# Attention and routed experts: the output projection over two pairs at once, and two neighbouring tokens in each partition

## The chip, the cores and the metric

The kernel runs on one core of a Trainium2 chip. The metric is device time in microseconds (us) of one execution, inputs and outputs in device memory. The engines of the core are TensorE (PE, with its weight loads as PEld), VectorE (DVE), ScalarE (ACT), GpSimd (POOL) and SyncE (SP, which here only issues transfers); they run side by side and wait for each other through semaphores.

## What is computed

`x` and the context are 128 sequences of 64 tokens with 128 values each, float32. First a cross attention with 16 heads of 64, causal, added to `x`; then a layer norm and eight experts, of which each token takes two:

```python
z   = layernorm(x)
q, k, v = z @ Wq, ctx @ Wk, ctx @ Wv            # 128 -> 1024 = 16 heads x 64
p   = softmax(mask(q k^T / 8))                  # 64 x 64 for each sequence and head, causal
x   = x + heads(p v) @ Wo + bo                  # 1024 -> 128: the output projection
y   = layernorm(layernorm(x))                   # the second one with gain and bias
w   = top-2 of softmax(y @ rW + rb), made to sum to 1
out = layernorm(x) + x  +  sum over two experts of w * (gelu(y @ W1[e] + b1[e]) @ W2[e] + b2[e])
```

The mask of the inputs is empty, so only the causal rule hides keys.

## The kernel before

**Stages.** A first stage does the attention and sends each normed token to the slots of its two experts in device memory; a second stage takes the slots in 71 tiles of 256 tokens, runs the experts and scatters the results; a tail adds them to `xs` and stores. `xs` holds all of `x` on chip for the whole kernel.

**Pairs, groups, turns.** Two sequences make a pair of 128 tokens, one token to each partition (`x_t`, L132). Four pairs make a group, and there are 16 groups; `group(g)` stands once in the program of each engine and loops over its four pairs with i = 0 to 3 (here: turns). Groups 0, 1 and 15 are written out, the others are loops of the hardware. The work of TensorE on the five PSUM banks of a ring goes in units with names: `P` the transposes of `z` and of the context, `K` the products for queries and keys (128x256), `V` for values (128x512), `T` the transposes of the probabilities of the pair before, `O` its attention products, `RZ`, `RL` and `RX` the routing of the group before. The list `ORDER` fixes their sequence, and every engine waits by counting units.

**One turn on TensorE** (L1062 to L1099): `P` in turns 0 and 2, first value half, score products (L1023), output projection of pair n-2 (`project`, L997: eight f32 products that hold `oT` as weights and move `wo_s`, into `o_ps`), then key and query units with the `T` halves between them, in turn 2 the transposes of `zrow` (`r_transposes`, L932, which wait for GpSimd), in turn 3 the routing ranks, the second value half, the attention products.

**One turn on VectorE** (L1442 to L1499): in turns 0 and 2 first `in_l` of the `P` unit, then the two halves of the scores (maximum, shift), then `add_attention` (L1247: `xs` of pair n-2 plus `o_ps`), in turn 1 the statistics of the finished group (L1469, the last of them `ve`), in turn 3 the routing behind the ranks (`route_c`), then the two normalising halves (sum, reciprocal, product). In turn 2 `route_b` and in turn 3 `route_a` stand ahead of the scores.

**ScalarE** does the exponentials and copies every unit of the ring out of PSUM, in the order of its list; `heads_unit` (L756) writes `oT` of one pair. **GpSimd** waits in turn 1 for the statistics (`x1_centre`, L576), then normalises, sends two of the scatters to the slots, waits for their landing and writes `zrow` (`z2_rows`, L586). **SyncE** loads one group of the context and of `x` ahead (`load_next`, L411) and stores the result at the end (`store`, L462).

## Time and profile before

| | |
|---|---|
| runs, median | 923.05 us (921.37 to 924.0, three runs) |
| profiled execution, own time | 928.75 us |
| its span, first to last instruction | 927.0 us |
| busy: TensorE, its weight loads, VectorE, ScalarE, GpSimd | 92%, 81%, 80%, 66%, 55% |
| mean granted clock of TensorE | 0.969 |
| attention stage | to about 695 us |

The profiler's page gives busy times, a chain of work that ended last, and groups of instructions; the trace behind it can be asked for single instructions in order of time. A view called a timeline has the start, the duration, the engine, the line, the operation and what it writes and reads; in brackets stands the time that the engine was idle before it and what ended that. Matmul records overlap, since they are pipelined: one starts before the one before it has ended. An f32 product of two f32 operands shows as two records with a weight load each.

### The profile page before, as it was taken

What the parts mean: (1) busy time and instruction counts of PE and PEld (TensorE: products, weight loads), DVE (VectorE), ACT (ScalarE), POOL (GpSimd) and SP (SyncE); (2) the same over time, 40 slices, a digit from 0 to 9 for tenths busy, and PEclk for the clock granted to TensorE, in tenths of its full rate; (3) what the DMA queues carried; (4) which work ended last, traced back from release to release, by engine and by line L of the source; (5) the groups of instructions that cost most, each with busy time, mean ns of one, the idle gap of its engine ahead of it and who ended that gap; (6) DMA issues with size and microseconds to landing.
All of it is one profiled execution on the core that took longest, in us unless ns stands there. A gap on an engine that the chain in (4) does not pass through costs nothing.

```text
span 927.0 us, 36120 instructions
## 1 busy us (share of the span) xinstructions
PE 850.5 (92%) x13368; PEld 747.4 (81%) x13368; DVE 739.3 (80%) x2238; ACT 607.2 (66%) x1317; POOL 505.9 (55%) x601
## 2 busy tenths in 40 slices
PE   8999899999999999999999999999878878888870
PEld 6889798888988898888888898899767767776750
DVE  5897789898988889898987989897958875656774
ACT  5576667776777677767767777667636545545663
POOL 3732545364645536374644536464436777777761
PEclk9899899999999999999999999999979999998995
DMA  9200101010010101011010101000012443336766
GB/s 289 54 25 3 40 12 41 6 40 22 29 34 11 40 6 40 9 42 32 14 37 9 40 6 40 16 24 15 11 47 70 125 116 98 99 96 178 223 194 215
DMA packets 55670, 56.71 MB, mean 61 GB/s; under 512 B 7336, under 2 KB 48594, under 8 KB 55602
## 3 DMA queue, kind: packets, MB, share of 16 engines
q1 hardware_dynamic: 46651, 37.94, 14.7%
q0 software_dynamic: 8640, 17.84, 5.7%
q8 instruction: 35, 0.57, 0.3%
q14 instruction: 34, 0.27, 0.1%
q10 hardware_dynamic: 310, 0.08, 0.0%
HBM read 32.62 MB, written 23.23 MB: 60 GB/s over the span
## 4 chain that ended last, share of the span: by engine, by line
PE 63%; DVE 10%; issue 10%; ACT 7%; POOL 6%; DMA 2%; DVEq 1%; ACTq 0%; SPq 0%; POOLq 0%
PE bank L1007 12%; PE bank L892 9%; PE bank L896 9%; PE bank L893 8%; PE bank L1023 7%; PE bank L992 6%; POOL mixed L694 5%; PE bank L975 5%; ACT kf L718 2%; ACT pT L746 2%; PE bank L945 2%; PE bank L920 1%; PE bank L1150 1%; DVE xs L1587 1%; DMA mixed<-kf,ix_i 1%
## 5 line engine op out<-in xcount | busy, mean ns | idle before, releaser
L892 PE MATMUL bank<-in_h,Ah 128*128 128x256 f32 x654 | 208.3, 319 | 17.2 <-DVE Al L1546 17.0
L765 ACT ACTIVATE pr<-pr 128x512 f32<-128x512 f32 x128 | 80.8, 631 | 190.9 <-DVE pr L1258 190.9
L694 POOL DMA_INDIRECT mixed<-kf,ix_i x142 | 143.9, 1013 | 46.5 <-issue 37.7
L718 ACT ACTIVATE kf<-bank 128x512 f32<-128x512 f32 x256 | 157.1, 614 | 2.5 <-PE bank L896 1.6
L892 PEld LDWEIGHTS bank<-in_h,Ah 128*128 128x128 f32 x654 | 125.2, 191 | 25.1 <-DVE Al L1546 21.6
L896 PE MATMUL bank<-in_h,Al 128*128 128x256 f32 x512 | 144.6, 282 | 0.0
L893 PE MATMUL bank<-in_l,Ah 128*128 128x256 f32 x512 | 144.4, 282 | 0.0
L605 POOL DMA_INDIRECT slots<-zrow,slot_ix x120 | 122.8, 1024 | 31.1 <-issue 21.8
L540 POOL TENSOR_TENSOR idle_p<-half 128x1 f32<-128x1 f32 x114 | 39.3, 345 | 180.1 <-DVE slot_ix L1349 156.4
L1007 PE MATMUL bank<-wo_s,oT 128*128 128x128 f32 x1024 | 133.8, 285 | 2.4 <-ACT oT L760 2.4
L1268 DVE TENSOR_TENSOR pr<-pr,ri 128x512 f32<-128x512 f32 x128 | 127.5, 996 | 4.4
L1007 PEld LDWEIGHTS bank<-wo_s,oT 128*128 128x128 f32 x1024 | 121.5, 195 | 6.9 <-ACT oT L760 2.7
L1256 DVE TENSOR_REDUCE mx<-bank 128x8 f32<-128x512 f32 x128 | 87.5, 683 | 21.7 <-PE bank L1023 21.5
L545 POOL TENSOR_TENSOR rs<-ve,half 128x4 f32<-128x4 f32 (+1 forms) x32 | 43.5, 1361 | 108.6 <-DVE ve L1197 79.6
L893 PEld LDWEIGHTS bank<-in_l,Ah 128*128 128x128 f32 x512 | 97.9, 191 | 0.0
L896 PEld LDWEIGHTS bank<-in_h,Al 128*128 128x128 f32 x512 | 97.1, 190 | 0.0
L1150 PE MATMUL bank<-kf,pr 128*128 128x128 f32 x568 | 84.5, 293 | 13.0 <-ACT pr L843 12.9
L1258 DVE TENSOR_TENSOR pr<-bank,mx 128x512 f32<-128x512 f32 x128 | 88.5, 692 | 4.4
L1150 PEld LDWEIGHTS bank<-kf,pr 128*128 128x128 f32 x568 | 70.8, 196 | 24.2 <-ACT pr L843 19.3
L1023 PEld LDWEIGHTS bank<-kf 64*64 64x64 f32 x4096 | 68.6, 138 | 24.3 <-issue 24.3
L1264 DVE TENSOR_REDUCE sm<-pr 128x8 f32<-128x512 f32 x128 | 86.5, 676 | 0.0
L992 PEld LDWEIGHTS bank<-pT,vf 64*64 64x64 f32 x4096 | 66.3, 136 | 19.2 <-issue 18.2
(190 smaller groups left out, 1922.7 us busy)
## 6 DMA issues: line engine op xcount, KB each, us to landing
kf<-slots SPq DMA_DIRECT2D x71, 130.0 KB, 2.2
kf<-mixed SPq DMA_DIRECT2D x12, 512.0 KB, 5.0
xs<-in_x_dram SPq DMA_DIRECT2D x16, 256.0 KB
c_in<-in_ctx_dram SPq DMA_DIRECT2D x16, 256.0 KB, 3.0
out_dram<-xs SPq DMA_DIRECT2D x16, 256.0 KB
mixed<-kf,ix_i POOLq DMA_INDIRECT x142
vf<-mixed SPq DMA_DIRECT2D x4, 512.0 KB, 4.4
slots<-zrow,slot_ix POOLq DMA_INDIRECT x120
```

The source lines that it names most:

```text
L605: pool.indirect_dma_start(out=slots, out_offset=bass.IndirectOffsetOnAxis(ap=ix[:, k, t:t + 1], axis=0), in_=rows[:, t, :], in_offset=None ...
L694: pool.indirect_dma_start(out=mixed, out_offset=bass.IndirectOffsetOnAxis(ap=ix_i[buf][:, j:j + 1], axis=0), in_=y_sb[buf][:, j, :], in_of ...
L718: act.activation(kfs[par][:, 2 * u:2 * u + 2, :], ring[gr.bank(name)].rearrange("p (h t) -> p h t", h=2), ACT.Copy).then_inc(act_ev, 1)
L892: pe.matmul(ps, lh, rh, start=True, stop=False)
L893: pe.matmul(ps, lh, rl, start=False, stop=False)
L896: return pe.matmul(ps, ll, rh, start=False, stop=True)
L992: last = pe.matmul(into[b][place, S * j:S * j + S], vf[par][seq, 2 * j + h2, :], pT[seq, j, 64 * (h2 ^ b):64 * (h2 ^ b) + 64], start=True, ...
L1007: last = pe.matmul(o_ps[:, 0:D], oT[:, j, :], wo_s[:, j, :], start=(j == 0), stop=(j == H // 2 - 1))
L1023: last = pe.matmul(s_ps[b][place, S * j:S * j + S], kfs[par][dims, j, toks], kfs[par][dims, H // 2 + j, toks], start=False, stop=True, ski ...
L1150: last = pe.matmul(into[:, j, :], hid[deep][:, c, j * P:(j + 1) * P], w_f[deep][:, c * D:(c + 1) * D], start=False, stop=(c == FC - 1), sk ...
L1258: dve.tensor_tensor(by_seq(par, t), src, mx[:, par, hs].unsqueeze(2).to_broadcast([P, 8, S]), ALU.subtract).then_inc(shifted, 1)
L1268: dve.tensor_tensor(by_seq(par, t), by_seq(par, t), ri[:, par, hs].unsqueeze(2).to_broadcast([P, 8, S]), ALU.mult).then_inc(probs, 1)
```

## The change

**Tokens.** `x_t`, `c_t` and `out_t` now put two neighbouring tokens into each partition: a block of 256 tokens (two pairs) is 128 partitions with 2 x 128 values, 1 KB in one piece. Column block 2m + t of `xs` then holds every second token of block m, and no longer pair 2m + t. The copies of the transposed input into `in_h` and `in_l` put the tokens back in order (written with a stride of two), so that everything behind them sees pairs as before.

**Projection.** `oT` holds two pairs. In turns 1 and 3 `project_two` makes eight products that hold `wo_s` as weights and move 256 columns of `oT`, for the two pairs that are done, into `turned_ps` (values by tokens). ScalarE copies that to `oD` (`turned_copy`), and TensorE turns it back with two transposes that take every second token (`project_back`), so that the rows match `xs`. VectorE adds both pairs in one instruction (`add_two`). Turns 0 and 2 have no projection. The last two pairs are projected together at the end (`project_last`), in the old form, with 16 products.

On VectorE the sum stands now behind the normalising halves, and the statistics of turn 1 behind the sum. On ScalarE, in turns 1 and 3, the second exponential and `turned_copy` come ahead of the first key copy.

```diff
-    x_t = x.rearrange("(n two) s d -> (two s) n d", two=2)
+    x_t = x.rearrange("b s d -> (b s) d").rearrange("(m p t) d -> p m (t d)", p=P, t=2)
...
-                act.activation(in_h[par][:, :, :], ps.rearrange("p (w t) -> p w t", w=2), ACT.Copy).then_inc(act_ev, 1)
+                act.activation(in_order(in_h[par]), as_read(ps), ACT.Copy).then_inc(act_ev, 1)
...
+            def turned_copy(m):
+
+                act.wait_ge(prj_ps, m)
+                act.activation(oD[:, :], turned_ps, ACT.Copy).then_inc(prj_ok, 1)
...
-                for j in range(H // 2):
-                    last = pe.matmul(o_ps[:, 0:D], oT[:, j, :], wo_s[:, j, :], start=(j == 0), stop=(j == H // 2 - 1))
-                last.then_inc(att_ps, 1)
+                for j in range(H // 2):
+                    last = pe.matmul(turned_ps, wo_s[:, j, :], oT[:, j, :], start=(j == 0), stop=(j == H // 2 - 1))
+                last.then_inc(prj_ps, 1)
+
+            def project_back(n, m, first=False):
+
+                pe.wait_ge(prj_ok, m)
+                if not first:
+                    pe.wait_ge(att_ok, n)
+                for t in range(2):
+                    last = pe.transpose(rows_ps[:, t * P:(t + 1) * P], oD[:, :].rearrange("p (q t) -> p t q", t=2)[:, t, :], ident[:, :])
+                last.then_inc(att_ps, 2)
...
-                    if not (first and i < 2):
-                        project(n - 2, gr.done(f"O{i - 1}1", 0) if i else kept.done("O31", 0))
+                    projects = i % 2 == 1 and not (first and i == 1)
+                    if projects:
+                        project_two(gr.done(f"O{i - 1}1", 0), first=first)
...
+                    if projects:
+                        project_back(n - 3, 2 * g + i // 2, first=first)
...
+            def add_two(n):
+                dve.wait_ge(att_ps, n + 2)
+                two = xs[:, bass.ds(n, 2), :]
+                dve.tensor_tensor(two, rows_ps.rearrange("p (t d) -> p t d", d=D), two, ALU.add).then_inc(att_ok, 2)
...
-                    if not (first and i < 2):
-                        if i == 2:
-                            dve.wait_ge(bo_ok, g + 1)
-                        add_attention(n - 2)
-                    if i == 1 and not first:
-                        dve.wait_ge(att_ok, GP * g)
-                        norm_stats(lambda t: xs[:, r * GP + t, :], norm[1], s1_ok, r)
-                        twice_normed(r)
...
                     normalize_half(n, par, 0)
                     normalize_half(n, par, 1)
+                    if i % 2 == 1 and not (first and i == 1):
+                        if i == 3:
+                            dve.wait_ge(bo_ok, g + 1)
+                        add_two(n - 3)
+                    if i == 1 and not first:
+                        dve.wait_ge(att_ok, GP * g)
+                        norm_stats(lambda t: xs[:, r * GP + t, :], norm[1], s1_ok, r)
+                        twice_normed(r)
```

What this does to the order of VectorE in turn 1, before, from the shift of the second half of the scores on (`bank` is PSUM; `sm`, `ri` and `pr` belong to a normalising half, `st`, `mv` and `ve` to the statistics):

```order
L1258 TENSOR_TENSOR pr<-bank,mx 128x8x64
L1249 TENSOR_TENSOR xs<-bank,xs 128x128
L1186 BN_STATS st<-xs 128x6 x4
L1189 MEMSET idle 128x1
L1191 BN_AGGR mv<-st 128x2 x4
L1193 TENSOR_SCALAR ve<-mv 128x4
L1197 TENSOR_SCALAR ve<-mv 128x4
L1264 TENSOR_REDUCE sm<-pr 128x8
L1266 RECIPROCAL ri<-sm 128x8
L1268 TENSOR_TENSOR pr<-pr,ri 128x8x64
```

and after, from the same shift on, with the first normalising half shown and the second left out:

```order
L1304 TENSOR_TENSOR pr<-bank,mx 128x8x64
L1310 TENSOR_REDUCE sm<-pr 128x8
L1312 RECIPROCAL ri<-sm 128x8
L1314 TENSOR_TENSOR pr<-pr,ri 128x8x64
...
L1295 TENSOR_TENSOR xs<-bank,xs 128x256
L1231 BN_STATS st<-xs 128x6 x4
L1234 MEMSET idle 128x1
L1236 BN_AGGR mv<-st 128x2 x4
L1238 TENSOR_SCALAR ve<-mv 128x4
L1242 TENSOR_SCALAR ve<-mv 128x4
```

The attention sum, twice as wide, and the six lines of statistics moved from ahead of the normalising halves to behind them.

TensorE in turn 3, before, from the score products to the first `T` half (the three rows of a key product stand twice in each unit):

```order
L1023 MATMUL bank<-kf 64x64 x32
L1007 MATMUL bank<-wo_s,oT 128x128 x8
L892 MATMUL bank<-in_h,Ah 128x256
L893 MATMUL bank<-in_l,Ah 128x256
L896 MATMUL bank<-in_h,Al 128x256
...
L975 MATMUL bank<-ident,pr 128x128 x4
```

and after:

```order
L1066 MATMUL bank<-kf 64x64 x32
L1030 MATMUL bank<-oT,wo_s 128x256 x8
L917 MATMUL bank<-in_h,Ah 128x256
L918 MATMUL bank<-in_l,Ah 128x256
L921 MATMUL bank<-in_h,Al 128x256
...
L1000 MATMUL bank<-ident,pr 128x128 x4
L1039 MATMUL bank<-ident,oD 128x128 x2
```

The eight products are wider, and two transposes of `oD` follow the first `T` half; in turns 0 and 2 the row of L1007 is gone and nothing stands in its place.

## Rows read from the trace of the kernel before

**Rows 1.** Page, busy us, share of the span and instructions of each engine.

```profile
PE 850.5 (92%) x13368; PEld 747.4 (81%) x13368; DVE 739.3 (80%) x2238; ACT 607.2 (66%) x1317; POOL 505.9 (55%) x601
```

**Rows 2.** Chain that ended last, a steady group: start us, us, what.

```profile
404.15 1.12 PE bank L1023 x64
...
414.05 1.12 PE bank L1023 x64
...
425.12 1.09 PE bank L1023 x64
...
445.36 1.13 PE bank L1023 x64
```

**Rows 3.** Timeline of VectorE, the same group: start us, us, then the instruction.

```profile
405.58 0.69 DVE L1256 TENSOR_REDUCE mx<-bank 128x8 f32<-128x512 f32 x1 [0.95 <-PE bank L1023]
...
408.23 0.28 DVE L1249 TENSOR_TENSOR xs<-bank,xs 128x128 f32 x1
...
410.08 0.17 DVE L1197 TENSOR_SCALAR ve<-mv 128x4 f32<-128x4 f32 x1
...
412.66 0.98 DVE L1268 TENSOR_TENSOR pr<-pr,ri 128x512 f32<-128x512 f32 x1
413.56 0.17 DVE L1318 TENSOR_REDUCE rq<-rt 128x4 f32<-128x32 f32 x1
...
416.16 0.68 DVE L1256 TENSOR_REDUCE mx<-bank 128x8 f32<-128x512 f32 x1
...
430.72 0.19 DVE L1338 TENSOR_TENSOR rt<-bank,next_slot 128x32 f32<-128x32 f32 x1 [0.44 <-PE bank L965]
...
437.65 0.68 DVE L1256 TENSOR_REDUCE mx<-bank 128x8 f32<-128x512 f32 x1
```

**Rows 4.** Timeline of GpSimd, the same group.

```profile
410.40 1.67 POOL L545 TENSOR_TENSOR rs<-ve,half 128x8 f32<-128x8 f32 x1 [4.59 <-DVE ve L1197]
...
417.97 1.03 POOL L554 TENSOR_TENSOR zrow<-xp,rs 128x512 f32<-128x512 f32 x1 [1.49 <-DMA slots<-zrow,slot_ix]
```

**Rows 5.** Timeline of TensorE, the same group, and one row of group 2.

```profile
405.20 2.05 PE L1007 MATMUL bank<-wo_s,oT 128*128 128x128 f32 x16
407.00 0.36 PE L892 MATMUL bank<-in_h,Ah 128*128 128x256 f32 x1
...
410.81 0.40 PE L892 MATMUL bank<-Vh,in_h 128*128 128x512 f32 x1
...
411.28 0.39 PE L896 MATMUL bank<-Vh,in_l 128*128 128x512 f32 x1
...
419.30 0.60 PE L929 MATMUL bank<-ident,zrow 128*128 128x128 f32 x4
...
423.25 1.06 PE L945 MATMUL bank<-rW_g,z2T 128*128 128x8 f32 x8
...
102.36 0.68 PE L920 MATMUL bank<-ident,z 128*128 128x128 f32 x2 [2.94 <-issue]
```

**Rows 6.** Waits from 100 to 680 us: us in total, times, longest us.

```profile
PEld bank L896 <- ACT pT L746: 6.0, 13, 2.1
```

**Rows 7.** Matmul records by tile, all of the span: ns min/median/max, first and last start.

```profile
L1007 PE MATMUL bank<-wo_s,oT x1024: 274/275/582, 42.0 to 694.2; 128*128 128x128 f32 x171
...
L892 PE MATMUL bank<-in_h,Ah x654: 277/284/579, 11.5 to 897.9; 128*128 128x256 f32 x164
...
L892 PE MATMUL bank<-Vh,in_h x128: 392/476/776, 17.7 to 677.8; 128*128 128x512 f32 x128
```

**Rows 8.** The same view, ScalarE's copy of the input.

```profile
L711 ACT ACTIVATE in_h<-bank x32: 597/672/675, 10.1 to 642.4; 128x512 fp32r<-128x512 f32 x32
```

**Rows 9.** Waits of SyncE's queue, all of the span.

```profile
SPq L414 <- PE bank L923: 538.6, 14, 41.7
...
SPq L138 <- DMA out_dram<-xs: 1.9, 1, 1.9
```

**Rows 10.** Stretch, us, busy us (x) of PE, PEld, DVE, ACT, POOL, PEclk, DMA, GB/s.

```profile
101.40:108.20 6.80, 5.84 (x78) 4.98 (x79) 3.39 (x13) 0.63 (x2) 4.40 (x7) 0.50 0.33 99
```

More of the change, by code:

```diff
@@ L130, in xattn_ffn_kernel @@
     assert S == 64 and D == P and H == 16 and E == 8 and FC == 2 and NG == 16
-    x_t = x.rearrange("(n two) s d -> (two s) n d", two=2)
-    c_t = ctx_in.rearrange("(n two) s d -> (two s) n d", two=2)
-    out_t = out.rearrange("(n two) s d -> (two s) n d", two=2)
+    x_t = x.rearrange("b s d -> (b s) d").rearrange("(m p t) d -> p m (t d)", p=P, t=2)
+    c_t = ctx_in.rearrange("b s d -> (b s) d").rearrange("(m p t) d -> p m (t d)", p=P, t=2)
+    out_t = out.rearrange("b s d -> (b s) d").rearrange("(m p t) d -> p m (t d)", p=P, t=2)
     CONSTS = 7 + 2 * E + 4 + 3
@@ L157, in xattn_ffn_kernel @@
         wo_s = sb("wo_s", [P, H // 2, D])
-        oT = sb("oT", [P, H // 2, P])
+        oT = sb("oT", [P, H // 2, 2 * P])
+        oD = sb("oD", [P, 2 * P])
         w1_raw = sb("w1_raw", [P, E, HF])
@@ L308, in xattn_ffn_kernel @@
         att_ps = sem("att_ps")
+        prj_ps, prj_ok = sem("prj_ps"), sem("prj_ok")
         att_ok = sem("att_ok")
@@ L346, in xattn_ffn_kernel, with twos @@
         block = es.enter_context(nc.Block())
+        def twos(rows):
+            return rows.rearrange("p (m t) d -> p m (t d)", t=2)
         def aligned_loop(engine, first, end):
@@ L355, in xattn_ffn_kernel, with as_read, in_order @@
         assert DONE <= ADD_FROM and len(ADD_AT) == FG and NT == 71
+        def as_read(ps):
+            return ps.rearrange("p (w t q) -> p w t q", w=2, t=2)
+        def in_order(t):
+            return t[:, :, :].rearrange("p w (q t) -> p w t q", t=2)
         def by_seq(par, b):
@@ L782, in group @@
                     seeds = not (last and i == GP - 1)
-                    if keyed:
-                        key_unit(gr, f"K{i}0")
-                    exp_half(n, par, 1)
+                    if i % 2 == 1 and not (first and i == 1):
+                        exp_half(n, par, 1)
+                        turned_copy(2 * g + i // 2)
+                        if keyed:
+                            key_unit(gr, f"K{i}0")
+                    else:
+                        if keyed:
+                            key_unit(gr, f"K{i}0")
+                        exp_half(n, par, 1)
                     if not (first and i == 0):
@@ L995, in attend, with project_two @@
                                 last.then_inc(unit, 1)
-            def project(n, taken):
+            def project_two(taken, first=False):
                 pe.wait_ge(act_ev, taken)
-                if isinstance(n, int) and n == 0:
+                if first:
                     pe.wait_ge(ld_w[3], 16)
@@ L1003, in project, with project_last @@
                     pe.wait_ge(w1_ok, 3)
-                else:
-                    pe.wait_ge(att_ok, n)
-                for j in range(H // 2):
-                    last = pe.matmul(o_ps[:, 0:D], oT[:, j, :], wo_s[:, j, :], start=(j == 0), stop=(j == H // 2 - 1))
-                last.then_inc(att_ps, 1)
+                for j in range(H // 2):
[4 more added lines that the diff above has]
+                if not first:
+                    pe.wait_ge(att_ok, n)
+                for t in range(2):
+                    last = pe.transpose(rows_ps[:, t * P:(t + 1) * P], oD[:, :].rearrange("p (q t) -> p t q", t=2)[:, t, :], ident[:, :])
+                last.then_inc(att_ps, 2)
+            def project_last(taken):
+                pe.wait_ge(act_ev, taken)
+                pe.wait_ge(att_ok, NP - 2)
+                for t in range(2):
+                    for j in range(H // 2):
+                        last = pe.matmul(rows_ps[:, t * P:(t + 1) * P],
+                                         oT[:, j, :].rearrange("p (q t) -> p t q", t=2)[:, t, :], wo_s[:, j, :],
+                                         start=(j == 0), stop=(j == H // 2 - 1))
+                last.then_inc(att_ps, 2)
             def scores_ready(n, i, keys):
@@ L1114, in _ @@
             group(NG - 1, last=True)
-            project(NP - 2, group_of(NG - 1, last=True).done("O31", 0))
             for t in range(2):
@@ L1119, in _ @@
             attend(tail, 0, 1)
-            project(NP - 1, tail.done("O01", 0))
+            project_last(tail.done("O01", 0))
             def rows_t(s, deep):
@@ L1243, in input_unit @@
                 dve.wait_ge(act_ev, gr.done(name, 0))
-                dve.tensor_tensor(in_l[par][:, :, :], ring[gr.bank(name)].rearrange("p (w t) -> p w t", w=2),
-                                  in_h[par][:, :, :].bitcast(F32), ALU.subtract).then_inc(dve_ev, 1)
-            def add_attention(n):
-                dve.wait_ge(att_ps, n + 1)
-                dve.tensor_tensor(xs[:, n, :], o_ps[:, 0:D], xs[:, n, :], ALU.add).then_inc(att_ok, 1)
+                dve.tensor_tensor(in_order(in_l[par]), as_read(ring[gr.bank(name)]),
+                                  in_order(in_h[par]).bitcast(F32), ALU.subtract).then_inc(dve_ev, 1)
+            def add_two(n):
+                dve.wait_ge(att_ps, n + 2)
+                two = xs[:, bass.ds(n, 2), :]
+                dve.tensor_tensor(two, rows_ps.rearrange("p (t d) -> p t d", d=D), two, ALU.add).then_inc(att_ok, 2)
             def shift_half(n, par, t):
@@ L1475, in group @@
                     normalize_half(n, par, 1)
+                    if i % 2 == 1 and not (first and i == 1):
+                        if i == 3:
[5 more added lines that the diff above has]
+                        twice_normed(r)
                     if last and i == 0:
```

21 lines of the change are left out of this document (11 added, 10 removed).

## The prediction

> **What bounds the kernel now.** I read the busy shares first, then the chain of waits through one steady group, then VectorE, GpSimd and ScalarE at the places where that chain could pass to them. TensorE is busy 92% of the span, VectorE 80% [rows 1], and the chain that ended last goes through one TensorE piece after another in the steady groups [rows 2]. So TensorE is the bound there, and what it issues counts one for one. That does not yet mean that work taken from TensorE is time gained: the reader should see how far the other engines are ahead, place by place.
>
> I call the four pairs of a group its turns 0 to 3 (the variable i) and cut them where the score products (L1023) start. In the group shown turn 1 starts at 404.15, turn 2 at 414.05, turn 3 at 425.12, and turn 1 of the next group at 445.36 [rows 2]: turns 1 and 2 take 20.97 us, turns 3 and 0 take 20.24, a group 41.21.
>
> Three hand-overs have almost no slack. (a) Turn 2: GpSimd has `zrow` ready at 417.97 + 1.03 = 419.00, and TensorE transposes it (L929) at 419.30 [rows 4, 5]. What GpSimd does before is one series that starts when VectorE delivers the statistics of the finished group (`ve`, 410.08 + 0.17 = 410.25), after an idle of 4.59 us [rows 3, 4]. (b) At the last value product ahead of the attention products TensorE waits for ScalarE's `pT`, 13 times [rows 6]; ScalarE works in order behind the exponentials, and these behind VectorE's shifted scores. (c) Turn 3: VectorE waits for the routing ranks from TensorE until 430.72 and then works without a gap until the shift of turn 0 at 437.65 [rows 3].
>
> **The output projection** leaves turns 0 and 2 and doubles in turns 1 and 3. Now it is 16 matmul records per pair with a weight load each (an f32 product shows as two records), from 405.20 until the key product at 407.00: 1.80 us [rows 5]. Afterwards it is 16 records per two pairs, each with 256 moving columns. No such record exists here, so I bound it. From below: in a run, a record with 128 columns takes (2.05 - 0.28) / 15 = 0.118 us and one with 8 columns (1.06 - 0.28) / 7 = 0.111, if its last one trails as long [rows 5, 7]. At 128 columns something other than the columns sets the pace; if that held at 256, the block would take 16 x 0.118 = 1.9 us. From above: an f32 record of 128 columns lasts 275 ns (582 at most), a key record of 256 columns 284 (579 at most), a value record of 512 columns 476 [rows 7]. An f32 record behaves as if each column counted twice, so 256 f32 columns should go like the 512 of the value products, which start (411.28 - 410.81) / 2 = 0.235 apart [rows 5]: 16 x 0.235 = 3.8 us. I take 3.8, since the durations agree at the median and at the slowest.
>
> The Trainium skill, "TensorE: Matmul & The Clock Gate", section "LDWEIGHTS (loading the stationary operand)", has a weight load cost its columns at 1.2 GHz, 107 ns for 128; the pace of 0.111 agrees, and by this rule alone the block would be the 1.9 us. But the Trainium skill's "FP8 and Floating Point Precision", section "TensorE Precision Notes", has true FP32 take four passes through the array; an estimate from that is 8 x 4 x 256 columns at 2.4 GHz, 3.4 us, near the upper end.
>
> Added behind it are two transposes; four take 0.60 us with the tail of the last [rows 5], so 0.2 us. A projecting turn gets 3.8 - 1.8 + 0.2 = 2.2 us more TensorE work, the other turns 1.8 us less. On TensorE alone that is 0.4 us lost per two pairs.
>
> **Turns 0 and 2 don't get their 1.8 us back.** Without the projection TensorE only reaches ScalarE's copies earlier and waits there (b). What turn 2 can gain is VectorE's delay: its shift starts at 416.16, 2.11 us after the scores began, against 1.43 in turn 1, where it waits for them (405.58) [rows 2, 3]. That is 0.7 us. Just ahead of that shift VectorE makes `in_l`, which the key product needs; the projection covered that wait, now it is bare, inside the same 0.7.
>
> **Turns 1 and 2: the statistics come later.** The attention sum, now of two pairs, and the statistics behind it stand after both normalising halves of VectorE. These run from 410.25 to 413.56, 3.3 us, 0.3 of it in an instruction of 0.98 instead of 0.69 that runs beside GpSimd's work [rows 3]; I take 3.0. The sum grows from 0.28 to about 0.42 (0.69 is what 512 elements take) [rows 3]. So `ve` comes 3.15 us later after the start of turn 1, and with it GpSimd's series: its two scatters and the wait for their landing, 1.49 us [rows 4], stand inside, so nothing in it runs ahead. `zrow` was ready 14.85 us after the start of turn 1 and will be at 18.0; the transposes follow 0.3 behind, at 18.3. Left alone TensorE would be there at 15.15 + 2.2 - 1.8 + 0.2 = 15.75: a bare stall of 2.5 us in each group. From L929 to the next scores it is 425.12 - 419.30 = 5.82 us. Turns 1 and 2 take 18.3 + 5.82 = 24.1 instead of 20.97: **+3.1 us**, and the same if the projection cost 2 us less.
>
> **Turns 3 and 0: the ranks come later.** They stand behind the longer projection: 430.72 - 425.12 + 2.2 = 7.8 us after the start of turn 3. From there VectorE needs 437.65 - 430.72 = 6.93 us to turn 0's shift, and the sum of two pairs (0.42), whose forerunner ran inside the wait for the ranks, now stands behind it: 15.15. From the shift to the next scores it is 445.36 - 437.65 = 7.71 [rows 2, 3]. Together 22.86 instead of 20.24: **+2.6 us**.
>
> ScalarE's added copy of 128x256 takes at most the 0.67 of one of 128x512 (L711 [rows 8]), in turns where it waits for VectorE anyway; I take 0, and 0.1 us a turn as the end. The strided `in_h` and `in_l` copies may cost nothing or up to double their 0.67 to 0.69 us [rows 3, 8]; only turn 0's `in_l` would show, 0 to +9 us in all. I take 0.
>
> **The packets.** SyncE spends 538.6 us waiting for TensorE to free the context buffer [rows 9], so the steady loads are hidden and worth nothing. Bare are the first loads and the wait for the last store, 1.9 us [rows 9]: 0 to -2 us, I take 0.
>
> **The sum.** Thirteen steady groups x 5.7 = +74. The first two groups have shorter routing series, so only the projecting turns count there, less the small gains of the others: about +5. The last group has turns 1 and 2 again (+3.1); of its last two projections the one ahead of the final attention goes (-1.8 or more) and the last doubles in length: about +1. That is +80.
>
> **The clock.** Here 2.94 us of idle TensorE (until 102.36) came with 6.8 us at a granted 0.50, 1.2 GHz, from 101.40 on [rows 5, 10]. The new stall of 2.5 us is a little shorter. I take a fall in half of the thirteen groups, of 5 us on average, half of it lost: +17 us, between 0 and 13 x 3.4 = +44.
>
> From the profiled execution that is 928.75 + 80 + 17 = 1026. It lies 5.7 us over the median of the runs shown, 923.05, so the forecast for the median is 1021 us.
>
> **The rivals.** *The clock holds*: 1004 us. *It falls in each group*: 1048. One case of 2.94 us can't decide between these and the forecast. *GpSimd's series shrinks*: if the scatters land sooner, turn 2 is set by (b) and turns 1 and 2 cost 2.2 - 0.7 = +1.5: (1.5 + 2.6) x 13 + 6 = +60, 983 us. Against it: only 1.49 us of the series is waiting. *The f32 records go at the pace of their weight loads*, 1.9 us a block: the stall at `zrow` only grows (+3.1 stays), turns 3 and 0 cost +0.7, so about +52, 975 us. *Faster*: the same pace, and VectorE, ScalarE and GpSimd keep up, so that turns 0 and 2 gain 1.8 each and turns 1 and 3 lose 0.3: -3.0 a group, -45 us in fifteen, 878 us. It decides where the new waits of a group stay under 3.0 us; at that pace I find 18.3 - (15.15 + 0.3 - 1.8) = 4.6 us for `zrow` alone. *Nothing that shows*: the packets are hidden and the records regrouped at the same total, 923 us; only if neither statistics nor ranks are waited for.
>
> **How the numbers follow.** Forecast (the clock falls in some groups) 0.33, clock holds 0.24, falls everywhere 0.14, GpSimd's series shorter 0.12, weight-load pace 0.07, faster 0.07, no change 0.03. Faster or slower means over 0.3%, about what a measurement of this kernel tells from no change. The likeliest is 1021; the range 977 to 1054 holds the first four with room for the strided copies, and leaves out some 0.17.
>
> **What would show it.** Right: `ve` some 9.25 us after the start of turn 1; TensorE idle about 2.5 us ahead of the `zrow` transposes, released by GpSimd, in each steady group; projection records 0.22 to 0.24 us apart; groups of about 47 us; stretches at half clock behind the stalls. Wrong: groups near 41 us, records 0.12 apart, or `zrow` ready before TensorE asks for it.

## The result and the profile after

| | before | after |
|---|---|---|
| median of the runs | 923.76 us (921.37 to 929.26, ten runs) | 1016.28 us (1011.98 to 1018.65, ten runs) |
| ratio | | 1.0984, 95% interval 1.0956 to 1.1011 |
| profiled execution, own time | 928.75 us | 1016.81 us |
| its span | 927.0 us | 1015.1 us |

The changed kernel takes 92.5 us more. The page of its profile, with the columns of [rows 1], and from its part on the DMA queues the packets:

```profile
PE 876.5 (86%) x12934; PEld 752.8 (74%) x12934; DVE 727.7 (72%) x2206; ACT 636.8 (63%) x1348; POOL 500.6 (49%) x601
...
DMA packets 43380, 56.70 MB, mean 56 GB/s; under 512 B 7335, under 2 KB 36305, under 8 KB 43313
```

Every engine is busy for a smaller share of a longer span: time was lost to waits, on all of them. The packets did get fewer (55670 before).

A steady group on TensorE, from the timeline (start us, us, then the instruction; L1066 are the score products that cut the turns, L1030 the projection, L954 the transposes of `zrow`, L917 the first of the key products, L970 the routing logits):

```profile
450.07 1.16 PE L1066 MATMUL bank<-kf 64*64 64x64 f32 x64
451.16 3.72 PE L1030 MATMUL bank<-oT,wo_s 128*128 128x256 f32 x16
454.53 0.47 PE L917 MATMUL bank<-in_h,Ah 128*128 128x256 f32 x1
...
461.87 1.16 PE L1066 MATMUL bank<-kf 64*64 64x64 f32 x64
...
468.42 1.08 PE L954 MATMUL bank<-ident,zrow 128*128 128x128 f32 x4 [2.69 <-POOL zrow L567]
...
475.30 1.16 PE L1066 MATMUL bank<-kf 64*64 64x64 f32 x64
...
487.94 1.16 PE L1066 MATMUL bank<-kf 64*64 64x64 f32 x64
490.63 0.38 PE L917 MATMUL bank<-in_h,Ah 128*128 128x256 f32 x1 [1.54 <-DVE in_l L1289]
...
498.07 1.16 PE L1066 MATMUL bank<-kf 64*64 64x64 f32 x64
```

Cut at the score products, turns 1, 2, 3 and 0 take 11.80, 13.43, 12.64 and 10.13 us, where they took 9.90, 11.07, 10.60 and 9.64 [rows 2; turn 0 of that chain starts at 435.72]. Turns 1 and 2 together grew from 20.97 to 25.23, turns 3 and 0 from 20.24 to 22.77, the group from 41.21 to 48.00. Turns 0 and 2, which lost their projection, did not get shorter: in turn 0 TensorE now waits 1.54 us for VectorE's `in_l`, and in turn 2 it stands still for 2.69 us until GpSimd has `zrow`.

VectorE and GpSimd in the same group:

```profile
457.06 0.42 DVE L1295 TENSOR_TENSOR xs<-bank,xs 128x256 f32 x1
...
459.04 0.16 DVE L1242 TENSOR_SCALAR ve<-mv 128x4 f32<-128x4 f32 x1
...
483.22 0.19 DVE L1384 TENSOR_TENSOR rt<-bank,next_slot 128x32 f32<-128x32 f32 x1 [2.87 <-PE bank L990]
...
490.42 0.68 DVE L1302 TENSOR_REDUCE mx<-bank 128x8 f32<-128x512 f32 x1
```

```profile
459.36 1.69 POOL L558 TENSOR_TENSOR rs<-ve,half 128x8 f32<-128x8 f32 x1 [8.25 <-DVE ve L1242]
...
466.93 1.34 POOL L567 TENSOR_TENSOR zrow<-xp,rs 128x512 f32<-128x512 f32 x1 [1.46 <-DMA slots<-zrow,slot_ix]
```

`ve` is done 459.20 - 450.07 = 9.13 us after the start of turn 1 (6.10 in [rows 2, 3]), and GpSimd's idle ahead of its series grew from 4.59 [rows 4] to 8.25 us. The chain that ended last follows just this way, where before it ran through TensorE (start us, us, what):

```profile
457.06 0.43 DVE xs L1295
...
459.04 0.17 DVE ve L1242
...
459.38 1.67 POOL rs L558
461.05 1.03 POOL xp L562
...
464.48 2.30 DMA slots<-zrow,slot_ix
...
466.93 1.35 POOL zrow L567
...
468.42 1.08 PE bank L954 x4
```

A table of stretches (us, busy us and instructions of PE, PEld, DVE, ACT, POOL, then the granted clock, DMA share, GB/s) shows the clock that comes with the stall, in turn 2 and in its 3.41 us from 467.97 on (the stall ends at 468.42):

```profile
461.87:475.30 13.43, 10.60 (x179) 9.38 (x178) 6.93 (x15) 8.41 (x16) 6.82 (x9) 0.87 0.03 10
...
467.97:471.38 3.41, 2.96 (x14) 2.99 (x15) 0.90 (x3) 1.79 (x5) 3.16 (x4) 0.51 0.00 0
```

TensorE runs there at 1.2 of its 2.4 GHz. Such a stretch stands behind the stall in twelve of the thirteen steady groups; in the one without (from 296.9 on) the same stall of 2.69 us is there, and the way from `zrow` to the next scores takes 5.57 us instead of 6.8 to 7.1. One more such stretch lies in a turn 0, where TensorE has waited 2.65 us for `in_l` (until 539.68).

### The profile page after: what moved, and what is told of

It is laid out like the page before. It is cut to its first block, busy times and chain, and to the rows that moved or that the text cites. A ratio compares the mean times of both kernels' runs of the same rounds, so it can differ in the third digit from the quotient of the medians.

```text
span 1015.1 us, 35235 instructions
## 1 busy us (share of the span) xinstructions
PE 876.5 (86%) x12934; PEld 752.8 (74%) x12934; DVE 727.7 (72%) x2206; ACT 636.8 (63%) x1348; POOL 500.6 (49%) x601
## 4 chain that ended last, share of the span: by engine, by line
DVE 27%; PE 19%; issue 17%; POOL 12%; DMA 6%; ACT 4%; DVEq 2%; POOLq 0%; ACTq 0%; SPq 0%
POOL mixed L707 5%; DVE mx L1302 5%; DVE sm L1310 4%; PE bank L1017 3%; DMA slots<-zrow,slot_ix 3%; PE bank L921 3%; PE bank L917 3%; DVE pr L1304 2%; PE bank L918 2%; DMA mixed<-kf,ix_i 2%; POOL rs L558 2%; POOL zrow L567 2%; DVE st L1231 2%; PE bank L1066 2%; PE bank L970 1%
## 5 line engine op out<-in xcount | busy, mean ns | idle before, releaser
L917 PE MATMUL bank<-in_h,Ah 128*128 128x256 f32 x654 | 217.6, 333 | 40.9 <-DVE in_l L1289 21.7
L917 PEld LDWEIGHTS bank<-in_h,Ah 128*128 128x128 f32 x654 | 131.6, 201 | 53.0 <-issue 26.7
L921 PE MATMUL bank<-in_h,Al 128*128 128x256 f32 x512 | 150.3, 294 | 0.0
L918 PE MATMUL bank<-in_l,Ah 128*128 128x256 f32 x512 | 150.3, 294 | 0.0
L553 POOL TENSOR_TENSOR idle_p<-half 128x1 f32<-128x1 f32 x114 | 32.4, 284 | 214.5 <-DVE slot_ix L1395 197.5
L1314 DVE TENSOR_TENSOR pr<-pr,ri 128x512 f32<-128x512 f32 x128 | 116.0, 906 | 4.4
L1030 PE MATMUL bank<-oT,wo_s 128*128 128x256 f32 x496 | 115.3, 386 | 0.0
L918 PEld LDWEIGHTS bank<-in_l,Ah 128*128 128x128 f32 x512 | 104.2, 203 | 0.8
L921 PEld LDWEIGHTS bank<-in_h,Al 128*128 128x128 f32 x512 | 103.4, 202 | 0.0
L1030 PEld LDWEIGHTS bank<-oT,wo_s 128*128 128x128 f32 x496 | 91.7, 190 | 13.3
L1066 PEld LDWEIGHTS bank<-kf 64*64 64x64 f32 x4096 | 66.3, 136 | 23.7 <-issue 23.7
```

The costliest lines, as they stand in the source:

```text
L917: pe.matmul(ps, lh, rh, start=True, stop=False)
L918: pe.matmul(ps, lh, rl, start=False, stop=False)
L921: return pe.matmul(ps, ll, rh, start=False, stop=True)
L1030: last = pe.matmul(turned_ps, wo_s[:, j, :], oT[:, j, :], start=(j == 0), stop=(j == H // 2 - 1))
L1314: dve.tensor_tensor(by_seq(par, t), by_seq(par, t), ri[:, par, hs].unsqueeze(2).to_broadcast([P, 8, S]), ALU.mult).then_inc(probs, 1)
```

## The experiments

My theory: the loss has two causes of about the same size. (1) The statistics stand behind the normalising halves, which makes `zrow` late and stalls TensorE at L954, with the clock behind it. (2) Two projections in one turn cost their full length there, and the relieved turns give little back; the late ranks belong to this. Rivals: the new form of the projection itself, the strided copies, the packets.

The table has the medians, the ratio to the kernel before on the same chip, and the turns of one steady group, cut at the score products in each timeline (of after, a_old_form, a_plain_copies and a_packets with the fall of the clock in turn 2 that nearly all their groups have; of the others without).

| kernel | median us | ratio (95%) | turns 1 + 2 | turns 3 + 0 | group |
|---|---|---|---|---|---|
| before | 923.76 | 1 | 20.97 | 20.24 | 41.21 |
| after | 1016.28 | 1.0984 (1.0956 to 1.1011) | 25.23 | 22.77 | 48.00 |
| b_stats_late | 969.1 | 1.0489 (1.0450 to 1.0528) | 23.51 | 20.24 | 43.75 |
| b_two_old | 969.37 | 1.0484 (1.0442 to 1.0526) | 22.12 | 22.04 | 44.16 |
| a_old_form | 1018.53 | 1.1002 (1.0955 to 1.1049) | 25.61 | 22.50 | 48.11 |
| a_old_early | 975.5 | 1.0544 (1.0502 to 1.0586) | 22.30 | 22.22 | 44.52 |
| a_filler | 1001.09 | 1.0804 (1.0757 to 1.0852) | 23.85 | 22.77 | 46.62 |
| a_rz_later | 983.06 | 1.0634 (1.0594 to 1.0675) | 22.50 | 22.74 | 45.24 |
| a_ranks_early | 992.32 | 1.0718 (1.0675 to 1.0762) | 23.91 | 21.58 | 45.49 |
| a_both | 960.54 | 1.0385 (1.0355 to 1.0415) | 22.48 | 21.57 | 44.05 |
| a_both_old_early | 970.44 | 1.0482 (1.0452 to 1.0513) | 22.82 | 21.41 | 44.23 |
| a_plain_copies | 1018.21 | 1.1002 (1.0972 to 1.1033) | 25.40 | 22.75 | 48.15 |
| a_packets | 1016.04 | 1.0984 (1.0956 to 1.1012) | 25.39 | 22.76 | 48.15 |
| b_one_product | 915.94 (one run) | | 20.81 | 19.89 | 40.70 |

### One half of the change alone: the late statistics

```diff
                     if not (first and i < 2):
...
                         add_attention(n - 2)
-                    if i == 1 and not first:
-                        dve.wait_ge(att_ok, GP * g)
-                        norm_stats(lambda t: xs[:, r * GP + t, :], norm[1], s1_ok, r)
-                        twice_normed(r)
...
                     normalize_half(n, par, 0)
                     normalize_half(n, par, 1)
+                    if i == 1 and not first:
+                        dve.wait_ge(att_ok, GP * g)
+                        norm_stats(lambda t: xs[:, r * GP + t, :], norm[1], s1_ok, r)
+                        twice_normed(r)
```

> The kernel before, with one edit: in turn 1 VectorE takes the sum and the statistics behind its two normalising halves, where the change puts them; projection, copies and packets stay as before. Theory (the late statistics, and TensorE's stall that they cause, are most of the loss): ve comes about 9.2 us after the start of turn 1 instead of 6.2, RZ can run at about 18.3 us, TensorE arrives there at about 15.2 and idles some 3 us in every steady group; 13 x 3.1 = +40 us, up to +60 if the clock also falls behind each stall: 965 to 985. Rival (the new projection's own price on TensorE is the loss, the statistics have slack): RZ still finds its rows ready, 922 to 930.

(Of the two steps that this text names, only the statistics moved; the sum stayed ahead of the halves.) 969.1 us. The timeline of TensorE in one of its groups (L1023 are the scores, L929 the transposes of `zrow`):

```profile
253.99 1.16 PE L1023 MATMUL bank<-kf 64*64 64x64 f32 x64
...
262.01 1.09 PE L929 MATMUL bank<-ident,zrow 128*128 128x128 f32 x4 [2.58 <-POOL zrow L554]
...
269.08 1.16 PE L1023 MATMUL bank<-kf 64*64 64x64 f32 x64
```

The stall is there with nothing of the projection touched, and only turn 2 grew, by about that stall. The clock fell behind it in four of thirteen groups, this one among them: turn 2 takes 15.09 us here and about 13.6 in the groups without a fall. The order of VectorE alone costs 4.9%.

### The other half alone: two projections in one turn

The old form, eight products (16 records of 128 columns) for each pair, both pairs in the odd turn, statistics ahead as before.

```diff
-        oT = sb("oT", [P, H // 2, P])
+        oT = sb("oT", [P, H // 2, 2 * P])
...
-                    if not (first and i < 2):
-                        project(n - 2, gr.done(f"O{i - 1}1", 0) if i else kept.done("O31", 0))
+                    if i % 2 == 1 and not (first and i == 1):
+                        for t in range(2):
+                            project(n - 3 + t, gr.done(f"O{i - 1}1", 0), t, first and t == 0)
```

> The kernel before, with one edit: both projections of two pairs run back to back in turns 1 and 3, each in its old form (8 products of 256 columns), oT doubled to hold both pairs; the sum and the statistics stay ahead of the normalising halves, layout and packets stay as before. Theory (TensorE's work of an odd turn is on the path to RX, RZ and the scores, and an even turn that is relieved gives nothing back): turns 3 and 0 grow by about 1.8 us (20.2 to 22.0), turns 1 and 2 by about 1 to 1.8 (21.0 to about 22.4): +2.7 to +3.6 a group, 955 to 970. Rival (the products are the same, so bundling is free, as an even turn gets shorter by what an odd one grows): 920 to 930.

(The 256 columns in this text are a slip: an old product moves the 128 of `wo_s`.) 969.4 us. The timeline of TensorE in a turn 0, first of the kernel before, then of this one, with the turn 1 behind it:

```profile
435.65 1.16 PE L1023 MATMUL bank<-kf 64*64 64x64 f32 x64
436.74 2.05 PE L1007 MATMUL bank<-wo_s,oT 128*128 128x128 f32 x16
438.55 0.36 PE L892 MATMUL bank<-in_h,Ah 128*128 128x256 f32 x1
```

```profile
327.91 1.16 PE L1024 MATMUL bank<-kf 64*64 64x64 f32 x64
330.33 0.38 PE L893 MATMUL bank<-in_h,Ah 128*128 128x256 f32 x1 [1.26 <-DVE in_l L1246]
...
335.39 0.47 PE L897 MATMUL bank<-Vh,in_l 128*128 128x512 f32 x1 [0.42 <-ACT pT L746]
...
337.79 1.16 PE L1024 MATMUL bank<-kf 64*64 64x64 f32 x64
338.88 3.84 PE L1008 MATMUL bank<-wo_s,oT 128*128 128x128 f32 x32
342.47 0.36 PE L893 MATMUL bank<-in_h,Ah 128*128 128x256 f32 x1
```

Turn 0 lost 1.8 us of work, which had covered the wait for `in_l`. In its place it got a wait of 1.26 us for `in_l` and one of 0.42 us for ScalarE's `pT`, 1.68 us together; it takes 9.88 us instead of 9.64. Turn 2 gave 0.6 back (11.07 to 10.46). The odd turns grew by 1.76 and 1.57. So bundling costs 4.8% by itself, and 1.0489 x 1.0484 = 1.0997: the two halves make the whole. In a steady group without a fall of the clock they add up as well: 41.21 + 2.54 + 2.95 = 46.70, and a_filler (below), which has the whole change and no fall, takes 46.62.

### The form of the projection, with the statistics late and early

```diff
-                        project_two(gr.done(f"O{i - 1}1", 0), first=first)
+                        project_last(gr.done(f"O{i - 1}1", 0), n - 3, first)
...
-                        project_back(n - 3, 2 * g + i // 2, first=first)
...
-                        turned_copy(2 * g + i // 2)
```

> The changed kernel, with the projection in its old form (16 products per odd turn on oT's columns taken two apart; no product turned back, no turned copy); the sum and the statistics stay late, behind the normalising halves. Theory (the late statistics are the loss, the new form only carries it): about as the changed kernel, 1008 to 1018. Rival (the turned product, its copy and the products back are the loss): 970 to 985, as with the statistics ahead of the halves.

1018.5 us: about the same as the changed kernel. Two projections in the old form cost as much in the same place, so the turned product, its copy and the products back are not what makes the change slower. With this, and the sum and the statistics moved ahead of the halves as well:

```diff
+                    if i % 2 == 1 and not (first and i == 1):
...
+                        add_two(n - 3)
+                    if i == 1 and not first:
...
+                        twice_normed(r)
                     if i == 3 and not first:
                         dve.wait_ge(unit, gr.done("RX"))
                         route_c(r, ring[gr.bank("RX")], dve_ev)
                     normalize_half(n, par, 0)
                     normalize_half(n, par, 1)
-                    if i % 2 == 1 and not (first and i == 1):
...
-                        add_two(n - 3)
-                    if i == 1 and not first:
...
-                        twice_normed(r)
```

> The changed kernel, with the projection in its old form (16 products per odd turn on oT's columns taken two apart, no product of 2 x 128 turned back, no turned copy) and the sum and the statistics ahead of the normalising halves, as in the kernel before; packets and ordered copies stay as changed. Theory (late statistics): ve about 7.2 us after the start of turn 1 instead of 9.1, RZ at about 16.4, stall below 1 us, turns 1 and 2 about 22.0 to 22.5 instead of 25.3: -2.9 to -3.6 a group, 965 to 980. Rival (packets and ordered copies cause a part of the loss): it stays above 990. Rival (the old form costs more on TensorE than it saves): above 1000.

975.5 us, 43 less, the price of the late statistics again. `ve` came 7.45 us after the start of turn 1 and the stall was 0.18 us. Of the 6 us over b_two_old most are in the odd turns (11.87 for 11.66, 12.36 for 12.17): the 32 records of a block last 4.04 us here (their starts lie 0.118 us apart), where the weights are read two columns apart, and 3.84 there (0.112), where they lie in one piece.

### The clock: TensorE kept busy in the stall

```diff
                 ring_free(gr, "RZ")
+                for k in range(11):
+                    pe.matmul(ring[gr.bank("RZ")][:, :], warm_b[:, 0:P], warm_b[:, :], start=True, stop=True)
                 pe.wait_ge(zn_ok, GP * r + GP)
```

> The changed kernel, with 11 products that nobody reads (bf16, 128 x 512) on TensorE in the stall at RZ, ahead of its wait for the rows of zrow; nothing else moves. They take about 2.4 us of the 2.7. Theory (the half clock behind RZ is caused by that stall): the clock stays at its upper level in the steady groups, RZ comes when it came (18.35 us after the start of turn 1), and from RZ to the scores of turn 3 it takes 5.6 us instead of 7.0: -1.4 a group in 12 groups, 996 to 1002. Rival (the clock falls from the work itself and not from the stall): 1012 to 1018. Rival (the products run over the stall's end): above 1018.

1001.1 us. The table of stretches, 200 to 650 us, first of the changed kernel, then of this one:

```profile
200.00:650.00 450.00, 402.16 (x6813) 349.39 (x6812) 327.62 (x907) 296.63 (x581) 204.28 (x247) 0.97 0.08 23
```

```profile
200.00:650.00 450.00, 423.08 (x7079) 356.04 (x7079) 337.16 (x936) 303.53 (x597) 211.17 (x254) 1.00 0.08 23
```

The added work of TensorE is useless, and the kernel is 15 us faster by the medians (17 by the ratios, as the kernel before took 927.18 us beside a_filler): no stretch at half clock is left in the steady groups. From the transposes of `zrow` to the scores it took 5.60 us everywhere. The falls come with the stall and go with it.

### The places of the routing on TensorE

RZ behind the last two key units of turn 2 (`ORDER` and `r_unit`, ScalarE's copy, move with it):

```diff
-                    if i == 2 and not first:
-                        r_transposes(gr, r)
...
                         key_unit(gr, f"K{i}2")
                         key_unit(gr, f"K{i}3")
+                    if i == 2 and not first:
+                        r_transposes(gr, r)
```

> The changed kernel, with one edit: RZ's transposes in turn 2 (and ScalarE's copy of them) stand behind the last two key units instead of ahead of them. Theory (TensorE idles 2.7 us at RZ because zrow comes late, and its clock falls behind that): TensorE arrives about 1.4 us later, the stall is about 1.3, and turns 1 and 2 fall from 25.3 to about 22.4 to 23.9, the lower one if the clock holds: -1.4 to -2.9 a group, 978 to 998. Rival (the path goes through VectorE and GpSimd whatever TensorE does meanwhile, so the scores of turn 3 come when they came): 1010 to 1018.

983.1 us: turns 1 and 2 take 2.73 us less, near the lower end of the expectation. The transposes still start 18.35 us after the start of turn 1; TensorE has used the time for what it would have done afterwards, and the clock holds:

```profile
262.81 1.16 PE L1066 MATMUL bank<-kf 64*64 64x64 f32 x64
269.36 0.63 PE L954 MATMUL bank<-ident,zrow 128*128 128x128 f32 x4 [1.03 <-POOL zrow L567]
273.51 1.16 PE L1066 MATMUL bank<-kf 64*64 64x64 f32 x64
```

RX right behind the projection of turn 3:

```diff
                         project_two(gr.done(f"O{i - 1}1", 0), first=first)
+                    if i == 3 and not first:
+                        r_ranks(gr, r)
...
-                    if i == 3 and not first:
-                        r_ranks(gr, r)
```

> The changed kernel, with one edit: in turn 3 the products for the ranks (RX) stand right behind the two-pair projection instead of behind two key units and the transposes of the probabilities. Theory (VectorE's 2.9 us wait for the ranks in turn 3 is what turns 3 and 0 lose beyond the projection's own growth): turns 3 and 0 fall from 22.77 to 21.5 or 22.0: -0.8 to -1.3 a group, 999 to 1006. Rival (turn 3 is TensorE's, the wait is idle time beside the path): 1012 to 1018.

992.3 us, 24 less, more than I expected. Turns 3 and 0 fell to 21.58, inside the expectation, 1.19 x 13 = 15 us. The rest is the clock: it fell in seven of the thirteen steady groups instead of twelve, for most of the run in every second one, though the stall at `zrow` was as long as ever (2.67 to 2.70 us in all thirteen). VectorE no longer waits for the ranks:

```profile
280.97 0.19 DVE L1384 TENSOR_TENSOR rt<-bank,next_slot 128x32 f32<-128x32 f32 x1
```

Both moves at once (the two diffs above), the change otherwise as it is:

> The changed kernel with both moves on TensorE: RZ behind the last key units of turn 2, RX right behind the projection of turn 3; the change's own form and the late statistics stay. Theory (the stall at RZ and the wait for the ranks add up, each in its own pair of turns): turns 1 and 2 about 22.5, turns 3 and 0 about 21.5 to 22.0: 965 to 977. Rival (the ranks were not on the path): 980 to 985.

960.5 us, the fastest kernel that keeps the bundle, and still 3.9% above the kernel before. Its turns show what is left:

```profile
236.01 1.16 PE L1066 MATMUL bank<-kf 64*64 64x64 f32 x64
...
245.22 1.16 PE L1066 MATMUL bank<-kf 64*64 64x64 f32 x64
246.31 3.72 PE L1030 MATMUL bank<-oT,wo_s 128*128 128x256 f32 x16
257.01 1.16 PE L1066 MATMUL bank<-kf 64*64 64x64 f32 x64
...
267.69 1.16 PE L1066 MATMUL bank<-kf 64*64 64x64 f32 x64
...
280.05 1.16 PE L1066 MATMUL bank<-kf 64*64 64x64 f32 x64
281.25 0.38 PE L917 MATMUL bank<-in_h,Ah 128*128 128x256 f32 x1
...
284.23 0.39 PE L917 MATMUL bank<-in_h,Ah 128*128 128x256 f32 x1 [0.42 <-ACT vf L766]
...
286.88 0.47 PE L921 MATMUL bank<-Vh,in_l 128*128 128x512 f32 x1 [0.42 <-ACT pT L759]
```

Turns 1 and 3 take 11.79 and 12.36, 1.9 and 1.75 over before, which is the longer block; turns 2 and 0 take 10.68 and 9.21, only 0.4 less each. In this turn 0 `in_l` is in time: the key products start 1.20 us after the scores, where they started 2.90 after them with the projection between (435.65 to 438.55, above). That saves 1.7 us, but then TensorE waits twice for ScalarE, and at these two places, from the start of one product to the start of the next, it takes 1.02 and 0.82 us instead of 0.35 and 0.29: 1.2 of the 1.7 us are lost again.

Both moves together with the old form and the early statistics (these two diffs with the two of the form, above):

> The changed kernel's layout, packets and ordered copies with the projection of two pairs in its old form, the sum and the statistics ahead of the halves, RZ behind the last key units of turn 2 and RX right behind the projection of turn 3. Theory: what is left of the loss is TensorE's: a second projection in an odd turn costs its 1.8 us and the even turns give only some of it back; turns 1 and 2 about 22.3, turns 3 and 0 about 21.2: 955 to 968, still above the kernel before. Rival (with nothing late left, two pairs at once are free or better): 915 to 930.

970.4 us, just above my range and slower than a_both (of the 10 us, 4.7 lie ahead of the steady groups: group 2 starts at 108.87 here and at 104.16 in a_both). With the rows of `zrow` in time, RZ's later place is no gain: turns 1 and 2 take 22.82, half a microsecond more than with RZ in its old place (22.30). Neither version beats the kernel before.

### What a single projection costs

```diff
-                for j in range(H // 2):
-                    last = pe.matmul(o_ps[:, 0:D], oT[:, j, :], wo_s[:, j, :], start=(j == 0), stop=(j == H // 2 - 1))
+                for j in range(1):
+                    last = pe.matmul(o_ps[:, 0:D], oT[:, j, :], wo_s[:, j, :], start=True, stop=True)
```

> The kernel before, with one of the eight products of each projection left (seven are left out, so the context is not projected). It shows how much of a single projection's 1.8 us a turn pays for. Theory (each turn has some slack on TensorE, so the second projection of a turn costs all of its 1.8 and the first only a part): turn 0 falls from 9.6 by less than 1.0, turn 1 from 9.9 by about 1.0, turns 2 and 3 from 11.0 and 10.6 by 0.6 to 1.6: a group 41.2 to about 37.5 to 38.5, 875 to 890. Rival (TensorE bounds every turn, all of 4 x 1.6 is on the path): 34.8 a group, 835 to 845.

915.9 us: both expectations missed, mine by 26 us. About 4 x 7/8 x 1.80 = 6.3 us of TensorE's work in a group were taken out, and the group fell by 0.5, from 41.21 to 40.70. The timeline of TensorE shows where it waits instead, here at the first key product of a turn 2 and at the ranks of turn 3:

```profile
244.08 0.38 PE L892 MATMUL bank<-in_h,Ah 128*128 128x256 f32 x1 [1.06 <-DVE in_l L1244]
...
257.66 0.19 PE L957 MATMUL bank<-chosen_b,upper_b 128*128 128x32 bf16 x1 [1.02 <-ACT vf L753]
```

Without this work TensorE only reaches what VectorE and ScalarE have not yet delivered. So the four projections were nearly free where they stood, each in the cover of such waits, and my expectation, which had them cost half of their length, was wrong. A second projection in a turn finds little cover left and costs 1.76 and 1.57 of its 1.8 us (b_two_old).

### The rivals: copies and packets

Copies in plain order:

```diff
-                act.activation(in_order(in_h[par]), as_read(ps), ACT.Copy).then_inc(act_ev, 1)
+                act.activation(in_h[par][:, :, :], ps.rearrange("p (w t) -> p w t", w=2), ACT.Copy).then_inc(act_ev, 1)
```

(and `in_l` on VectorE in the same way)

> The changed kernel, with the copies of the turned input (in_h on ScalarE, in_l on VectorE) in plain order instead of two apart; tokens then stand out of order, so attention mixes other tokens and the output is not the reference's. Theory (the copies last as long with either order, 0.67 and 0.68 us): no difference, 1012 to 1020. Rival (copies that read two apart hold up VectorE or ScalarE): below 1010.

1018.2 us, no difference: the strided copies are free. Packets of 512 bytes:

```diff
-    x_t = x.rearrange("b s d -> (b s) d").rearrange("(m p t) d -> p m (t d)", p=P, t=2)
+    x_t = x.rearrange("b s d -> (b s) d").rearrange("(m p t) d -> p m t d", p=P, t=2)
```

(`c_t`, `out_t` and `twos` in the same way)

> The changed kernel, with x, context and output moved in packets of 512 bytes again (the same tokens to the same partitions, in rows of four dimensions, so that each token is a packet of its own). Theory (the loads end long before they are waited for): no difference, 1012 to 1020, a group 47.9 to 48.2. Rival (the packets of 1 KB bring a part of what the turns lose): above 1022.

1016.0 us, but this tells nothing of packets, since the edit did not do what its text says:

```profile
DMA packets 43380, 56.70 MB, mean 56 GB/s; under 512 B 7335, under 2 KB 36305, under 8 KB 43313
```

That is the number of the changed kernel: two tokens that lie side by side at both ends moved as 1 KB here, with the rows written either way. It was a second measurement of the changed kernel. What speaks on the packets is b_two_old (512 bytes) beside a_old_early (1 KB): its longer groups (44.52 for 44.16) explain 0.36 x 13 = 4.7 of the 6 us between them. The traces say more. With either size SyncE's queue waits for TensorE to free the context buffer (538.6 us before [rows 9], 612.3 after), and engines wait for a load of `x` or of the context only in the first 10 us of the span (before 2.0 and 0.9 us, after 2.2). The last store is waited for 1.9 us [rows 9] and 1.8 us. So there is little that a packet size could change, for better or worse, though its effect alone was not measured.

## Why the prediction was right, and where it was wrong

1021 was predicted, 1016.28 measured, with the slower side at 0.90. (The sum as it is written, 928.75 + 80 + 17 - 5.7, gives 1020. What it calls the shift at 405.58, 416.16 and 437.65 is the maximum ahead of it, L1256 [rows 3]; the differences hold all the same.) By its own steps:

- **`ve` and the stall at `zrow`: as predicted.** `ve` 9.13 us after the start of turn 1 (9.25 predicted), transposes at 18.35 (18.3), idle ahead of them 2.69 (2.5). GpSimd's series did not shrink; it grew by 0.3, since `zrow` took 1.34 instead of 1.03 us [rows 4]. Without a fall of the clock turns 1 and 2 take 23.85 (a_filler), +2.9; predicted +3.1.
- **The ranks: as predicted, with luck in the terms.** Turns 3 and 0 take 22.77 against 22.86, and VectorE has the ranks 483.22 - 475.30 = 7.92 us after the start of turn 3 (7.8). But the block ahead of them grew by 1.57 us instead of 2.0, and the two transposes of `oD` behind it cost 0.58 instead of 0.2:

```profile
480.67 0.60 PE L1000 MATMUL bank<-ident,pr 128*128 128x128 f32 x4
481.34 0.50 PE L1039 MATMUL bank<-ident,oD 128*128 128x128 f32 x2
481.60 0.36 PE L917 MATMUL bank<-in_h,Ah 128*128 128x256 f32 x1
```

  From the transposes of `pr` to the next key product it is 0.93 us here and was 0.35 before. The weight load of L1039 waits 0.3 us of that for `oD`, eleven times from 110 to 640 us: this is ScalarE's added copy, which I had put at nothing. a_ranks_early showed that half of the growth, 1.2 us, was the wait for the ranks.
- **The projection block: mis-sized by 0.4.** I took the upper end, 3.8 us; it is 454.53 - 451.16 = 3.37 us, 0.21 a record (most starts lie 0.216 us apart, just under the 0.22 to 0.24 named as a sign). The odd turns grew by 1.9 and 2.0 instead of 2.2; behind turn 1 the stall swallows the difference. The estimate from the four passes that the Trainium skill, "FP8 and Floating Point Precision", section "TensorE Precision Notes", has for FP32, 3.4 us, is what the trace shows; the 1.9 us by the weight loads alone is not.
- **"Turns 0 and 2 don't get their 1.8 us back": right, with the wrong wait in turn 0.** I put it on ScalarE's `pT`. In b_two_old 1.26 of 1.68 us are VectorE's `in_l`, which I had named for turn 2 alone; ScalarE is turn 0's main wait only once `in_l` is in time (a_both). Turn 2 gave 0.6 there, for which I had 0.7.
- **The clock: frequency and price were both wrong, and cancelled by luck.** I took a fall in half of the thirteen groups, 5 us long, half of it lost: +17. It fell behind the stall in twelve, 3.41 us long, and cost 1.2 to 1.5 us each: 12 x 1.4 = +17. That is the condition of my rival "it falls in each group", for which I had 1048; the rival's price of 3.4 us a fall was too high by more than half. *The clock holds* had 1004; a_filler, which makes it hold, gave 1001 (998 by its ratio).
- **The first two groups: missed.** I added 5 us for them; turn 0 of group 2 starts at 104.71 us in the trace after and at 104.68 in the trace before. The longer projections are there (group 0 is 1.2 us longer), but the idle of 2.94 us and the 6.8 us at half clock around it [rows 5, 10] are gone, and group 1 is 1.0 shorter. This idle belongs to the old form: 2.4 to 2.9 us in every run that has it, 0.25 in every run with the new one. Why is not shown.
- **Copies: right but for one, packets: open.** The strided copies cost nothing that shows, the added copy the 0.3 us in turn 3; what the packets give was not measured apart.
- **The last group and the rest: about right.** From the start of group 15 to the end it takes 285.0 us, 284.9 before; I had +1.

The sum: between the profiled executions thirteen steady groups grew by 625.38 - 537.42 = 88.0 us (predicted 74 + 17 = 91), the rest by 0.1 (predicted 6); the medians grew by 92.5 (predicted 97). The forecast held because its large term, the two late hand-overs, was read from the hand-overs themselves; that the errors in the clock and around the projection cancelled was luck. The rival *faster* fell with its point of decision: TensorE's new waits at `zrow` and `in_l` alone are 2.69 + 1.54 = 4.23 us a group, over the 3.0 it allowed, and VectorE's at the ranks grew from 0.44 [rows 3] to 2.87. Its pace of the records was not met either (0.21 instead of 0.12).

The experiments give the loss of a group in layers: 48.00 with the clock falling, 46.6 without, 45.24 with RZ where the rows are ready, 44.05 with the ranks early as well, 41.21 before. The last 2.84 us are what the bundle leaves (b_two_old, which has nothing else of the change, is 2.95 over before), and no version here takes them back. To have `in_l` earlier is not enough: in turn 0 of a_both it is in time, and ScalarE's copies hold the turn instead.

## What to carry to other kernels

Here several engines need about the same time for a step, and moving work of one of them between steps lost twice: the fuller step paid nearly all of it and the emptier one waited for the others. So before bundling, measure the step without the work; a removal that gains 0.5 of 6.3 us says that the work lay in the cover of other waits, and that a turn without it will hardly get shorter, whatever the busy share of 92% suggests. And when an edit changes the order on one engine in passing, price that order by the hand-overs that had no slack: here it cost as much as everything else in the change.

## What the runs showed of the hardware

- An f32 product on 256 columns starts its records 0.216 us apart, one on 128 columns 0.112 (the 0.118 of the prediction takes in a longer first step, 0.214): 8 products on 256 columns (3.37 us) save little against 16 on 128 (32 records, 3.59 us from 338.88 to 342.47 in b_two_old).
- Much the same idle of TensorE, 2.17 to 2.80 us and mostly 2.56 to 2.71, came with 3.41 us at half clock in twelve, seven or four of thirteen groups (after, a_ranks_early, b_stats_late), and an idle of 1.03 us (a_rz_later) in none of them. In a_ranks_early stalls equal to 0.03 us came with a fall in one group and without in the next. The length of a stall alone did not decide it here; what did stays open.
- Useless products that fill a stall made the kernel 15 us faster (a_filler).
- Weights read two columns apart cost 0.2 us in 32 loads (4.04 against 3.84 us, a_old_early and b_two_old).
